# Expert layer of a four-part sequence kernel: the routing weight moves from the expert rows to the final sum, and the row buffers wait for the scatter

### What is the reference?

```python
def _L1_ffn_ref(x, W1, b1, W2, b2, Wg, bg):      # x is layer-normed
    gate_logits = jnp.einsum('bsd,de->bse', x, Wg) + bg
    topk_w, topk_i = jax.lax.top_k(gate_logits, 2)
    topk_w = jax.nn.softmax(topk_w, axis=-1)
    w = jnp.sum(jax.nn.one_hot(topk_i, num_experts) * topk_w[..., None], axis=-2)
    h = jax.nn.gelu(jnp.einsum('bsd,edf->bsef', x, W1) + b1, approximate=False)
    out = jnp.einsum('bsef,efd,bse->bsd', h, W2, w)
    out = out + jnp.einsum('bse,ed->bsd', w, b2)
    return out
...
x = x + _L1_ffn_ref(_layernorm(x, axis=-1), L1_ffn_W1, ...)
```

### What does the change do?

The expert rows no longer carry the weight: `ybuf` is now a plain copy, and the final sum multiplies each half by `dp` while adding, one 128x128 tile at a time (8 instructions for a group where there were 2). The softmax steps move in the VectorE chain from before the slots to behind the tile table, and the copy of `dp` into the rows is gone. SyncE now waits, before it reloads a row buffer, for the scatter of the tile five before to have landed; it waited for that tile's index and `ybuf`.

```diff
-        DIFF, MEMBER, PLACED, TABLE, GATE_STEPS = 3, 7, 16, 27, 29
+        DIFF, MEMBER, PLACED, TABLE, GATE_STEPS = 3, 7, 12, 23, 28
...
-            dve.wait_ge(d_e.sem, 1)
-            link(dve.tensor_scalar(dden[:, :], dexp[:, :], 1.0, None, ALU.add))
-            link(dve.reciprocal(dp[:, 0, :], dden[:, :]))
-            link(dve.tensor_tensor(dp[:, 1, :], dexp[:, :], dp[:, 0, :], ALU.mult))
-            dve.wait_ge(xg_set.sem, 1)
-            link(dve.tensor_copy(xg[:, :, :, D + 2], dp[:, :, :]))
             dve.wait_ge(d_count.sem, 1)
...
             link(dve.tensor_scalar(tex_i, tex, float(NE - 1), None, ALU.min))
 
+            dve.wait_ge(d_e.sem, 1)
+            link(dve.tensor_scalar(dden[:, :], dexp[:, :], 1.0, None, ALU.add))
+            link(dve.reciprocal(dp[:, 0, :], dden[:, :]))
+            link(dve.tensor_tensor(dp[:, 1, :], dexp[:, :], dp[:, 0, :], ALU.mult))
             for m in range(NSLOT):
...
                 if i >= NBUF:
-                    sp.wait_ge(e_idx.sem, i - NBUF + 1)
-                    sp.wait_ge(e_y.sem, i - NBUF + 1)
+                    sp.wait_ge(e_sent[i % NBUF].sem, turns_of(None, i - NBUF))
                 sp.dma_start(rowbuf[i % NBUF], rows[ds(row, P), :]).then_inc(e_row[i % NBUF].sem, 16)
...
-                    act.activation(ybuf[n % NBUF], bank[4 + n % 2][:, 0:P], ACT.Identity,
-                                   scale=rowbuf[n % NBUF][:, D + 2:D + 3]).then_inc(e_y.sem, 1)
+                    act.activation(ybuf[n % NBUF], bank[4 + n % 2][:, 0:P], ACT.Copy).then_inc(e_y.sem, 1)
...
-                a = acc[:, g * GW:(g + 1) * GW]
+                tiles = range(g * TG, (g + 1) * TG)
                 for m, done in ((0, f_first), (1, f_acc)):
-                    dve.tensor_tensor(a, a, parts[:, m, g * TG:(g + 1) * TG, :].rearrange("p t d -> p (t d)"),
-                                      ALU.add).then_inc(done.sem, 1)
+                    for t in tiles:
+                        a = xtok[:, t, :]
+                        ins = dve.scalar_tensor_tensor(out=a, in0=parts[:, m, t, :], scalar=dp[:, m, t:t + 1], in1=a,
+                                                       op0=ALU.mult, op1=ALU.add)
+                    ins.then_inc(done.sem, 1)
```

### What did one profiled run look like?

The page is one execution under the profiler, slowest core; times in us unless marked ns, Lnnn a source line. Parts: engine busy times, 40 slices in busy tenths (PEclk is TensorE's granted clock), DMA queues, the critical chain, the costliest instruction groups (busy, mean ns, idle before and its releaser), DMA issues.

```text
span 2204.7 us, 64862 instructions
## 1 busy us (share of the span) xinstructions
PE 2016.6 (91%) x21583; PEld 1410.9 (64%) x21583; DVE 1511.4 (69%) x3398; ACT 1686.3 (76%) x4267; POOL 1437.2 (65%) x1617
## 2 busy tenths in 40 slices
PE   4799999999999999999999999999999968987476
PEld 2366666666666666666666666666666645655376
DVE  6577777777777777777777777777777635665334
ACT  2589898888889898888888898988888845654145
POOL 2777878777777778777777778787777611121443
PEclk7899999999999999999999999999999978998588
DMA  2232223322232222322223322234442420000023
GB/s 79 52 77 51 57 73 75 69 49 64 65 84 63 60 53 58 89 64 63 49 64 80 78 54 57 54 84 111 99 106 49 107 84 2 1 0 1 29 60 105
DMA packets 189653, 138.79 MB, mean 63 GB/s; under 512 B 47822, under 2 KB 181268, under 8 KB 189444
## 3 DMA queue, kind: packets, MB, share of 16 engines
q1 hardware_dynamic: 187300, 133.14, 25.3%
q0 software_dynamic: 2272, 4.72, 0.7%
HBM read 28.41 MB, written 14.96 MB: 20 GB/s over the span
## 4 chain that ended last, share of the span: by engine, by line
PE 59%; issue 20%; ACT 8%; DVE 7%; POOL 3%; SPq 1%; DMA 0%; ACTq 0%; POOLq 0%; DVEq 0%
PE bank L605 7%; PE bank L619 6%; PE bank L556 6%; PE bank L579 6%; PE bank L511 6%; PE bank L560 5%; PE bank L529 5%; PE bank L538 4%; PE bank L638 4%; ACT pr L706 4%; PE bank L569 3%; PE bank L591 3%; PE bank L519 3%; DVE t L763 3%; DVE t L764 3%
## 5 line engine op out<-in xcount | busy, mean ns | idle before, releaser
L706 ACT ACTIVATE pr<-bank,mx 128x64 f32<-128x64 f32 x1536 | 335.7, 347 | 0.3 <-DVE mx L784 0.2
L763 DVE TENSOR_TENSOR t<-bank,rot_t 128x512 f32<-128x512 f32 x384 | 262.8, 684 | 95.6 <-PE bank L556 90.8
L853 POOL TENSOR_TENSOR qr<-t 128x512 f32<-128x512 f32 x192 | 245.6, 1279 | 121.6 <-DVE t L764 121.6
L841 POOL TENSOR_TENSOR qr<-qr,rn 128x512 f32<-128x512 f32 x192 | 200.4, 1044 | 175.3 <-DVE rn L746 175.3
L764 DVE TENSOR_TENSOR t<-bank,rot_t 128x512 f32<-128x512 f32 x384 | 261.0, 680 | 0.0
L856 POOL TENSOR_TENSOR kr<-t 128x512 f32<-128x512 f32 x192 | 245.7, 1280 | 0.0
L859 POOL TENSOR_TENSOR sqh<-sq 128x512 f32<-128x512 f32 x192 | 244.4, 1273 | 0.0
L668 ACT ACTIVATE sq<-bank 128x512 f32<-128x512 f32 x192 | 114.3, 595 | 157.5 <-DVE t L764 157.4
L714 ACT ACTIVATE kBD<-bank 64x512 f32<-64x512 f32 x384 | 229.3, 597 | 3.1 <-PE bank L538 0.8
L556 PE MATMUL bank<-wqkv,xs 128*128 128x512 f32 x384 | 207.8, 623 | 11.9 <-ACT sq L668 4.3
L605 PE MATMUL bank<-kBD,qT 128*32 128x128 f32 x6144 | 207.5, 276 | 0.4 <-ACT bank L653 0.3
(11 more groups left out here) (211 smaller groups left out, 4302.4 us busy)
## 6 DMA issues: line engine op xcount, KB each, us to landing
vBD<-vS SPq DMA_DIRECT2D x1152, 64.0 KB, 2.0
vBD<-vS SPq DMA_DIRECT2D x576, 32.0 KB, 1.9
wqkv<-in_L_ffn_Wqkv_dram SPq DMA_DIRECT2D x12, 768.0 KB, 6.7
rows<-const SPq DMA_DIRECT2D x4, 2244.0 KB, 11.0
wo<-in_L_ffn_Wo_dram SPq DMA_DIRECT2D x12, 256.0 KB, 2.8
t<-rows SPq DMA_DIRECT2D x39, 66.0 KB, 1.7
vBD<-in_L_ffn_W_dram SPq DMA_DIRECT2D x1, 2048.0 KB, 8.5
vBD<-in_L_ffn_W_dram SPq DMA_DIRECT2D x8, 256.0 KB, 6.9
```

Source lines behind the costliest of these rows:

```text
L706: ins = act.activation(pr[:, slot % 2, hd, :], bank[5][:, hd * 64:(hd + 1) * 64], ACT.Exp, bias=mx[:, slot % 2, hd:hd + 1])
L763: dve.tensor_tensor(t1[:, m], src, tab[:, 0, :].unsqueeze(1).broadcast_to([P, HH, DH]), ALU.mult)
L841: pool.tensor_tensor(x, x, rn[:, slot, half * HH:(half + 1) * HH].unsqueeze(2).broadcast_to([P, HH, DH]), ALU.mult).then_inc(norm.sem, 1)
L853: pool.tensor_tensor(qr[:, slot].rearrange("p (h d) -> p h d", d=DH), t1[:, 0], t2[:, 0], ALU.add).then_inc(q_add.sem, 1)
```

### How long did it take before?

| | before |
|---|---|
| median of 3 runs | 2206.11 us (2204.12 to 2206.8) |
| profiled execution, own time | 2206.8 us |
| its span | 2204.7 us |
| PE busy | 2016.6 us (91%) |
| ACT busy | 1686.3 us (76%) |
| DVE busy | 1511.4 us (69%) |
| POOL busy | 1437.2 us (65%) |
| PE busy, PEclk from 2140 to 2184 us | 44.00 of 44.00 us, 1.00 |
| PE busy, PEclk from 2184 to 2204 us | 3.51 of 20.00 us, 0.68 |

### What happened to the run time?

The edit cost 1.0% of the run time.

| | before | after |
|---|---|---|
| median of 5 runs | 2206.11 us (2203.35 to 2209.42) | 2229.8 us (2225.53 to 2232.54) |
| ratio | | 1.0104, 95% interval 1.0086 to 1.0122 |
| span of the profiled execution | 2204.7 us | 2227.1 us |
| PE busy, span | 2016.6 us (91%) | 2019.6 us (91%) |
| first to last transpose of the 39 tiles | 2108.54 to 2182.51: 73.97 us | 2110.68 to 2202.98: 92.30 us |

The kernel is 1.04% slower. The spans differ by 22.4 us. Of these, 18.3 us arise between the first and the last transpose and 2.0 us behind the last scatter. The remaining 2.1 us are there before the first transpose (2110.68 against 2108.54), and they were there already at the gate's sum of the one-hots (2060.25 against 2058.04), ahead of every step that the change moves; repeated runs of one kernel lie up to 9 us apart.

The account below looks back on a forecast made before the run. The prediction took TensorE to set the tile stage's pace before, and the new wait before a row buffer's reload to set it after. Sum: 2206 + 16 (tiles) + 2 (end) = 2224 us, range 2214 to 2242.

Parts of the forecast that it names:

- TensorE paces the stage, so the cheaper output copy gains nothing: Tile stage: TensorE, busy 44.00 of 44.00 us, starts transposes 1.90 us apart, so a quicker ScalarE copy gains nothing.
- The new wait closes a loop of three tiles: Row buffer reload: it waits for tile n's scatter, holding up tile n+5's transpose, three iterations after that of n+2.
- The round takes 7.1 us, 2.37 us a tile: Tile stage: from transpose n+2 through scatter and reload to transpose n+5 about 7.1 us, against 5.69 us before.
- Tiles 5 to 38 pay, 16 us: Tile stage: 34 tiles each take 2.37 us instead of 1.90 us, 16 us more in all.
- The sums add 2 us at the end: Final sums: eight multiply-adds at about 0.28 us take 2.3 us where a pair took 1.42 us; some 2 us more.
- The shorter gate chain is worth nothing: Before the slots: the four softmax steps taken away ran while TensorE counted, so moving them gains nothing.
- The clock could fall: Tile stage, worse case: TensorE idles a fifth of each iteration; if its granted clock falls, the time reaches 2240 us.

### Why was the prediction right, and where its sizes were off?

The change made the kernel 1.04% slower, 2206.11 to 2229.8 us, and the main cause is the wait before the reload of a row buffer. Put alone into the kernel before, that wait gave 2229.32 us (ratio 1.0106). With it taken out of the changed kernel, the time was 2207.14 us (ratio 1.0007, interval 0.9997 to 1.0016). The forecast was 2224 us with a range of 2214 to 2242 us, for this reason; the direction and the mechanism held.

- **TensorE paces the stage, so the cheaper output copy gains nothing.** Held for the stage without the new wait: ScalarE's copy went from 384 to 293 ns, and the changed kernel with the old waits was not faster; its transposes stayed 1.90 us apart. Inside the closed loop the copy does count. With the new wait and the old copy, the scatter of tile n started 2.98 us after the transpose of tile n+2; with the new copy it was 2.85 us. A third of that difference for each of 34 tiles is an estimated 1.5 us, which no run separated.
- **The new wait closes a loop of three tiles.** Held, and shown by the number of buffers. The tile that needs the buffer is five on, but tile n's output is made in iteration n+2, so three iterations carry the whole round. With four buffers (two iterations) a tile took 4.05 us, with five 2.49, and with seven TensorE's 1.90; the times were 2282.75, 2229.8 and 2206.7 us. Six buffers gave 2213.57 us: the mean fits, but rare slow transfers still show.
- **The round takes 7.1 us, 2.37 us a tile.** Too small. The terms that the prediction names add up to 2.88 + 2.23 + 0.2 + 1.7 = 7.01 us, which it took as 7.1. The trace after has (2202.98 - 2118.26) / 34 = 2.49 us a tile, or 7.5 us a round. In means over the 34 rounds, the scatter of tile n started 2.85 us after the transpose of tile n+2 (forecast 2.88), the reload was issued 2.58 us later (2.43), and the transpose of tile n+5 started 2.05 us after that (1.7). SyncE issued a reload 0.16 us after the landing, close to the 0.2 us of the estimate. So the undersized terms are the two transfers, and less by their usual size than by their slow cases: the median to landing was 1.8 us for the reload and 2.3 us for the scatter, but the longest took 2.9 and 3.3 us. The prediction had one scatter and the median of the reloads, and a loop pays the mean. 34 x 0.12 us are 4 us.
- **Tiles 5 to 38 pay, 16 us.** They paid 34 x (2.49 - 1.90) = 20 us. The first five transposes were closer together than before (7.6 against 9.5 us), which leaves 18.3 us for the stage. Another 2.1 us arose ahead of the stage. Neither these 2.1 us nor the 1.9 us of the first transposes were in the forecast; that they cancel is luck.
- **The sums add 2 us at the end.** Held: from the last scatter's landing to the end it took 16.0 us against 13.9. One multiply-add was forecast at 0.28 us; 32 in 9.22 us are 0.288 us. The run with seven buffers has these 2 us as well (15.9 us) and is still level with the kernel before. In its profiled execution the first five transposes took 8.3 instead of 9.5 us, which is part of the difference.
- **The shorter gate chain is worth nothing.** Held. The slot computation still starts with the end of TensorE's count; VectorE waited 1.86 us for it instead of 0.92 us, and the first scatter to `rows` came 5.26 us after the sum of the one-hots in both (2058.04 to 2063.30, and 2060.25 to 2065.51).
- **The clock could fall.** It didn't: 1.00 from 2140 to 2184 us with PE busy for 36.31 of 44.00 us. With four buffers it did, to a mean of 0.86 with PE busy for 87 of 138 us, and the work between transpose and output grew as the prediction had said: from 2.85 to 3.34 us in the mean.

The landing of a scatter is one of the two longest steps of the loop: the last one took 2.23 us from its start for 64 KB, the median was 2.3 us. The Trainium skill (DMA: Bandwidth & Descriptors, section "Anatomy of one DMA — SWDGE (gpsimd) path") gives a fixed cost of about 2.0 us for such a transfer, most of it waiting for the receipt of the last write, plus bytes at 436 GB/s. By that page an estimate is 2.0 + 0.15 = 2.15 us; the trace agrees with 2.23 us.

### What carries over to other kernels?

When a wait moves from "produced" to "landed", follow the buffer once around: add up the steps from the iteration that produces to the one that reuses, count how many iterations of the pace-setting engine lie between them (buffers minus the depth of the software pipeline, not buffers), and compare. Leave slack beyond the mean: a round of about 7.5 us against 7.58 us of cover still cost 0.4%, and against 9.5 us nothing. Price the transfers of a closed loop by their mean over many, slow ones included, and look how many landings a median rests on: here it was 8 of 39 reloads. Ask also whether the new wait is needed: the changed kernel reads nothing from a row buffer after the transpose and the index, and with the old waits it took 2207.14 us.

### What did the runs show that was not expected?

A few transfers of 64 to 66 KB took one to two microseconds longer than the rest, and not only where a wait closes the loop. With six buffers and the old waits, where nobody waits for a reload, the longest took 2.8 us at a median of 1.8 us. The traces name a suspect: the transfers of program code, "instruction" in the list of DMA queues, of which those on q8 bring 16 KB in one packet that took 0.88 to 1.56 us. Here are the queues of the kernel after from 2173.8 to 2176.8 us, and the reload issued there, which took 2.9 us:

```profile
q8 instruction: 1, 0.02, 2.7%
...
t<-rows SPq DMA_DIRECT2D x1, 66.0 KB, 2.9
```

In the five traces with the new wait, 17 of 168 reloads were issued more than 3.0 us after the start of the scatter that they waited for. In 16 of these 17 cases a q8 packet was in flight within 2.3 us of that start; in the other 151 it was so 15 times. The two go together in time, but no run changed the code transfers, so the cause stays open.
